# Two units of a latent attention moved into the tail of the state space layer before it

**Trace summary.** How to read it: one execution, slowest core, us unless ns; L and a number is a source line. 1 busy time by engine, 2 the same in 40 slices (tenths; PEclk the granted TensorE clock), 3 DMA queues, 4 the chain that set the end, 5 groups by cost and what they waited for, 6 DMA issues and landing times. The chain is left out here.

```text
span 4000.2 us, 57432 instructions
## 1 busy us (share of the span) xinstructions
PE 3640.9 (91%) x19890; PEld 2557.8 (64%) x19890; DVE 3057.2 (76%) x7071; ACT 2285.9 (57%) x5546; POOL 1405.8 (35%) x896
## 2 busy tenths in 40 slices
PE   6888988999899989999999998788899889989998
PEld 2334334344566778997888896555566568746877
DVE  7999989999787667667888886678577785565776
ACT  7576776776565532223555457678677652254446
POOL 4989888999100000001333323377321200030000
PEclk8988999999999999999999999889999999989999
DMA  4555555667531000000000001000000000100000
GB/s 146 159 153 161 172 154 172 190 180 236 184 89 45 28 24 27 27 11 16 1 1 1 1 1 44 16 1 1 13 2 2 21 25 1 47 0 23 1 1 22
DMA packets 145017, 240.34 MB, mean 60 GB/s; under 512 B 23400, under 2 KB 67696, under 8 KB 142040
## 3 DMA queue, kind: packets, MB, share of 16 engines
q1 hardware_dynamic: 114051, 212.75, 17.4%
q10 hardware_dynamic: 30676, 23.93, 1.8%
HBM read 210.08 MB, written 26.54 MB: 59 GB/s over the span
## 5 line engine op out<-in xcount | busy, mean ns | idle before, releaser
L1315 DVE TENSOR_TENSOR_SCAN db<-PS,db 128x512 f32<-128x512 f32 x512 | 591.7, 1205 | 46.2 <-ACT PS L1280 33.2
L209 PE MATMUL PS<-db,cst 128*128 128x512 f32 x1024 | 500.7, 629 | 25.3 <-DVE db L1320 25.3
L216 PE MATMUL PS<-cst,p 128*128 128x128 f32 (+1 forms) x2880 | 397.5, 284 | 50.0 <-DVE pt L3557 14.4
L2288 POOL TENSOR_TENSOR rb<-rb,tb 128x512 f32<-128x512 f32 x32 | 42.9, 1342 | 1089.4 <-DVE tb L2283 1089.4
L216 PEld LDWEIGHTS PS<-cst,p 128*128 128x128 f32 (+1 forms) x2880 | 333.0, 148 | 124.3 <-issue 58.6
L209 PEld LDWEIGHTS PS<-db,cst 128*128 128x128 f32 x1024 | 202.4, 202 | 288.5 <-issue 236.7
L209 PE MATMUL PS<-xnT,W 128*128 128x256 f32 (+2 forms) x880 | 324.7, 511 | 44.2 <-ACT gate L1112 15.3
L1261 POOL TENSOR_TENSOR db<-W,b 128x1024 f32<-128x1024 f32 x128 | 307.5, 2429 | 60.3 <-DVE W L1197 45.7
L1261 POOL TENSOR_TENSOR db<-du,b 128x1024 f32<-128x1024 f32 x128 | 304.9, 2408 | 40.0 <-PE PS L209 38.5
L209 PEld LDWEIGHTS PS<-xnT,W 128*128 128x128 f32 (+1 forms) x880 | 169.3, 198 | 172.6 <-issue 114.1
L2139 ACT ACTIVATE W<-PS,W 128x512 f32<-128x512 f32 x144 | 98.7, 689 | 288.7 <-PE PS L209 270.9
(11 more groups left out here) (476 smaller groups left out, 8462.9 us busy)
## 6 DMA issues: line engine op xcount, KB each, us to landing
b<-bc_rows SPq DMA_DIRECT2D x256, 256.0 KB, 3.8
c<-bc_rows SPq DMA_DIRECT2D x256, 256.0 KB, 4.0
qk<-fore_qk SPq DMA_DIRECT2D x48, 294.5 KB, 2.9
fore_qk<-W ACTq DMA_DIRECT2D x48, 256.0 KB, 3.5
W<-in_we SPq DMA_DIRECT2D x9, 1024.0 KB, 5.0
W<-in_w SPq DMA_DIRECT2D x50, 128.0 KB, 3.9
fore_v<-W ACTq DMA_DIRECT2D x24, 256.0 KB, 3.4
v<-fore_v SPq DMA_DIRECT2D x6, 1024.0 KB
```

Of the source, the lines that this page charges most:

```text
L209: ins = T.matmul(out, l, r, start=first and i == 0, stop=last and i == len(pairs) - 1)
L216: ins = T.transpose(bank[0:m, c:c + r], s, ident[0:r, 0:r])
L1315: V.tensor_tensor_scan(db[:, f, r], self.ring.PS[:, self.BANKS[x % 3], r], db[:, f, r], 0.0, ALU.mult, ALU.add).then_inc(self.sc.sem, 1)
L2288: e.eng.tensor_tensor(self.rb[t % 2], self.rb[t % 2], self.tb[t % len(self.tb)], ALU.add).then_inc(self.rg.sem, 1)
```

**Timings so far.**

- median of 3 executions: 4000.73 us (3993.58 to 4006.89)
- the profiled execution: 4001.98 us, its span 4000.2 us
- mean granted TensorE clock: 0.955
- busy: PE 3640.9 us (91%), DVE 3057.2 (76%), ACT 2285.9 (57%), POOL 1405.8 (35%)
- last scan of layer 0 begins: 1020.9 us

**Reference program.**

```python
x = x + _L0_attn_ref(_layernorm(x), ...)      # layer 0: bidirectional state space scan, D_INNER 512, 16 states
x = x + _L0_xattn_ref(ctx_1024, _layernorm(x), ...)   # layer 1: latent attention

# layer 0
dA, dBu = jnp.exp(delta[..., None] * A), delta[..., None] * Bm[:, :, None, :] * u[..., None]
h = dA_t * h + dBu_t ; y = jnp.einsum('bdn,bn->bd', h, C_t)     # forward and backward in time, then gate and W_out

# layer 1: 16 heads of 64; latents are the normalised x (256 rows), the keys are 77 context rows and the latents
q = latents @ Wq ; k, v = split(concat(context, latents) @ Wkv)
softmax(q k^T / 8) v @ Wout
```

**Patch.** Layer 1's loop begins at step 2. Its units 0 and 1 are done by layer 0's code: on PE the scores of unit 0 in two halves, ahead of the sums of steps 255 and 256, and those of unit 1 behind the last sum; on DVE the maxima of unit 0 ahead of the last gate product, the maxima of unit 1 and the normalisation of unit 0 behind it, the normalisation of unit 1 between the second and third addition to X; on ACT the exponentials of both behind the last decay. For this the four reserved PSUM banks go back to the ring one by one, as soon as PE has passed the second-last unit's sums in program order, each with its own last reader. The tiles p0, p1 and sm of layer 1 are placed first, over tiles of layer 0 that are no longer read; the q and k tile lies behind them. The loads of q and k wait each for what was stored for it, those from the third on also for the end of the decays and of GpSimd's products; the load of the first batch's values is issued when the last sum is done, instead of behind the layer's entry. The sums of the units 253 and 254 are both done at step 255, and only that of 255 at step 256. The fourth chunk's norm starts in step 4 of layer 1's loop instead of step 0.

```diff
+    def back_each(self, freed):
+
+        assert sorted(j for j, _ in freed) == sorted(j for j, _ in self.kept)
+        for j, token in freed:
+            self.freed[j] = (token,)
+            self.free.append(j)
+
     def back(self, freed):
...
         self.nxt.early, self.nxt.brisk = {0: 83, 1: 147, 2: 204}, (2,)
-        self.nxt.late, self.nxt.dense = {3: -1}, True
+        self.nxt.late, self.nxt.dense = {3: 3}, True
         self.fore = Fore(E, mine[:, offsets(SPEC[0])[1]:WREG], self.todo)
...
+        if t >= self.NU - 1:
+            return [t - 2, t - 1] if t < self.NU else [t - 1]
         return ([t - 3] if t >= 3 and self.on_pool(t - 3) else []) + ([t - 1] if t and not self.on_pool(t - 1) else [])
...
             self.fore.pe(e, i, self.nxt)
+            if i - 2 == self.NU - 1:
+                self.ring.back_each(self.last_reads())
+                self.after.pe_scores(e, 0, (0,))
+            elif i - 2 == self.NU:
+                self.after.pe_scores(e, 0, (1,))
             if 0 <= i - 2 <= self.NU:
                 self.pe_tail(e, i - 2)
+        self.after.pe_scores(e, 1)
         for t in range(12, 16):
...
             self.ring.release(("x", 0, t), self.x(t + 1))
-        self.ring.back(self.made(self.NU - 1))
+
+    def last_reads(self):
+
+        n = 2 * self.NU
+        return [(self.BANKS[x % 3], self.sc(x + 1)) for x in range(n - 3, n)] + [
+            (self.CBANKS[0], self.made(self.NU - 1))]
...
                    self.fore.act)
+        for u in range(self.after.BEFORE):
+            self.after.act_exp(e, u)
...
                    self.nothing)
+        self.after.dve_max(e, 1)
+        self.after.dve_norm(e, 0)
         for j in range(4):
             self.dve_to_x(e, 12 + j)
+            if j == 1:
+                self.after.dve_norm(e, 1)
...
         if i == self.NU:
+            self.after.dve_max(e, 0)
             self.dve_y(e, 7)
...
+    def head_stored(self, f):
+
+        first, last = (self.of_block[self.blocks.index(x)] for x in (("kc", 0, f - f % 2), ("qk", 0, f)))
+        return [self.sent[self.at[o]](self.nth_at(o) + 1) for o in (*range(*first), *range(*last))]
+
     def sp(self, e, step, norm):
...
-    NK = 333
+    NK, BEFORE = 333, 2
...
         inner = 128 * F
+        self.begin = self.BEFORE if self.many else 0
         self.inner, self.NU = inner, NB * F
...
         self.nq, self.nv = (1, 2) if self.many else (2, 3)
+        self.p, self.sm = [], []
         if self.many:
-            self.ahead = 4096 // (S + self.NK)
+            self.p = [split(E.tile(f"p{i}_{n}", 4 * 336), 4) for i in range(2)]
+            self.sm = [E.tile(f"sm{i}_{n}", 12) for i in range(6)]
+            self.ahead = F
             self.qk = split(E.tile("qk_1", F * (S + self.NK)), F)
...
         self.v = [split(E.tile(f"v{i}_{n}", 3 * inner), 3) for i in range(self.nv)]
-        self.p = [split(E.tile(f"p{i}_{n}", 4 * 336), 4) for i in range(3)]
+        self.p += [split(E.tile(f"p{i}_{n}", 4 * 336), 4) for i in range(len(self.p), 3)]
         self.pt = [E.tile(f"pt{i}_{n}", 1536) for i in range(2)]
-        self.sm = [E.tile(f"sm{i}_{n}", 12) for i in range(6)]
+        self.sm += [E.tile(f"sm{i}_{n}", 12) for i in range(len(self.sm), 6)]
         self.ot = [split(E.tile(f"ot{i}_{n}", F * S), F) for i in range(1 if self.many else 2)]
...
-        for token in self.fore.stored():
-            e.wait_ge(*token)
+        M = self.prev
         for u in range(self.ahead):
+            if u == self.BEFORE:
+                e.wait_ge(*M.aa(2 * M.NU))
+                e.wait_ge(*M.gb(M.NU))
+            for token in self.fore.head_stored(u):
+                e.wait_ge(*token)
             self.sp_heads(e, u)
+        for token in self.fore.stored():
+            e.wait_ge(*token)
+        e.wait_ge(*M.ys(M.NU))
+        self.sp_values(e, 0)
...
                 self.sp_heads(e, u)
-            if u == 1:
-                self.sp_values(e, 0)
-            elif u == 7:
+            if u == 7:
                 self.E.load_weights(e, self.n)
...
         self.enter(e)
-        for s in range(self.NU + 6):
+        for s in range(self.begin, self.NU + 6):
             self.inn.pe(e, s, self.inn.late)
...
         self.enter(e)
-        for s in range(self.NU + 6):
+        for s in range(self.begin, self.NU + 6):
             self.inn.act(e, s, self.inn.late)
...
             V.tensor_scalar(self.pen, self.mu.bitcast(U8), -1.0, 1e30, ALU.add, ALU.mult).then_inc(self.pent.sem, 1)
-        for s in range(self.NU + 6):
+        for s in range(self.begin, self.NU + 6):
             self.inn.dve(e, s, self.inn.late)
...
                     self.dve_piece(e, b, i)
-            if 0 <= s - 1 < self.NU:
+            if self.begin <= s - 1 < self.NU:
                 self.dve_norm(e, s - 1)
...
-    def pe_scores(self, e, u):
+    def pe_scores(self, e, u, halves=(0, 1)):
         T, NK = e.eng, self.NK
...
         q, k = self.q[b % self.nq], self.k[b % self.nq]
-        for it in range(2):
+        for it in halves:
             banks = [self.ring.take(e, ("s", self.n, u, 2 * it + h), self.ex(4 * u + 2 * it + h + 1)) for h in range(2)]
```

More of the change, by code:

```diff
@@ L1626, in sp_ahead @@
     def sp_ahead(self, e):
+        M = self.prev
+        for u in range(self.ahead):
+            if u == self.BEFORE:
[3 more added lines that the diff above has]
+                e.wait_ge(*token)
+            self.sp_heads(e, u)
         for token in self.fore.stored():
             e.wait_ge(*token)
-        for u in range(self.ahead):
-            self.sp_heads(e, u)
+        e.wait_ge(*M.ys(M.NU))
+        self.sp_values(e, 0)
     def sp_all(self, e):
```

**Forecast.** The prediction took ScalarE to bound layer 1's opening: 16 us won before unit 4 minus 6 us given back to the norm is 10 us, so 3991 us, with 3981 to 4000 in eight cases of ten.

**Outcome.** Run time stayed within half a per cent, down by 0.2%.

Twenty executions of each kernel: 3991.6 us median after (3978.23 to 4004.74) against 4000.34 us before (3988.39 to 4015.09). The ratio is 0.998, with a 95% interval of 0.997 to 0.9989, so the change gains 4.4 to 12 us, 8 us at the ratio, 8.7 us by the medians. The profiled execution of after took 3993.47 us, its span 3991.6 us; that of before had a span of 4000.2 us.

The account below looks back on a forecast made before the run.

Parts of the forecast that it names:

- The opening is bound by ScalarE, not by TensorE: Layer 1's opening, 1036.05 to 1058.10: ScalarE is busy for 17.93 of 18 us, while TensorE has gaps.
- The layer before ends 1 to 2 us sooner: Layer 0's tail: reordered scores and sums save 1 to 2 us, so layer 1 starts at about 1034.7.
- Unit 4 starts 16 us sooner: Layer 1's opening: TensorE has about 7.4 us of work before unit 4's scores, which start near 1042, 16 us earlier.
- About 6 us are given back in the steps 4 to 8: Layer 1, steps 4 to 8: ScalarE needs 27 us with the norm against 21.15; about 6 us are lost.
- Saved transfers change nothing: Layer 1's loads: heads and values land in time, so saved transfers change nothing.
- The strongest way to the other side: Layer 1, steps 2 to 8: short waits hold TensorE at 1.2 GHz, 30 us more, 4020 us; slower given 0.05.

**Why the prediction was right, and where a step of it was not.**

The forecast was 3991 us, 10 us less than before; it took 3991.6 us, 8.7 us less. The path was in the main the forecast one, but that the total came within 1 us is partly luck, as the gain is known only to 4.4 to 12 us. The main cause is that layer 1's opening was bound by ScalarE, and the change takes work and waiting away from ScalarE there: from layer 1's first scores to the start of its unit 8 it took 38.97 us before and 30.80 us after, of which 5.2 us are less busy time of ScalarE (about 4.1 of them the exponentials of the two moved units) and 3.0 us less idle time. With the fourth chunk's norm started four steps later and no unit moved, the same stretch took 35.15 us. So by the traces the late norm accounts for 3.8 us and the two moved units for 4.4 us on top of it. With the units moved and the norm started in the first step of layer 1's loop, it took 31.62 us: the units are worth 7.4 us without the late norm, and the two gains overlap.

Step by step:

- **The opening is bound by ScalarE, not by TensorE.** Right: 20.07 of 22.05 us busy before, while TensorE had gaps and a granted clock of 0.77. After the change TensorE has no gap from the entry to unit 4.
- **The layer before ends 1 to 2 us sooner**, because the scores of unit 0 fall into a wait and the sum of unit 253 leaves the last run of TensorE. Wrong: layer 1 entered at 1035.83 instead of 1036.05, and from the end of layer 0's last product on VectorE to the end of the last addition to X it took 12.5 us against 12.6. The sum did not leave the run, it went to its front: the run began 1.18 us sooner (1018.69 against 1019.87), but its first eight records took 5.40 us, mostly at the lower level (1.2 GHz instead of 2.4), where they took 3.70 with the clock full, and the second half of unit 0's scores then held TensorE for 0.76 us ahead of the last sum. So the sums ended only 0.2 us sooner. At full clock there is nothing to win either, since the last sum starts as soon as VectorE's last product is there, give or take 0.2 us: the tail took 11.05 us with the old order of sums (the kernel before with the late norm alone) and 11.05 us with the new one (the whole change with the norm spread over sixteen steps). What made the tail 12.5 us long is the clock, and neither the order of the sums nor the added scores moved it.
- **Unit 4 starts 16 us sooner**, 7.4 us after the entry. 15.3 us measured (1042.84 against 1058.10), 7.0 us after the entry; what lacks is the missing earlier end of layer 0.
- **About 6 us are given back in the steps 4 to 8**, since the norm's 11.3 us on ScalarE exceed its slack of about 1 us a unit and the next scores wait for the exponentials to free their banks. Right in mechanism and near in size: the four units took 23.79 us instead of 16.92, 6.9 us, of which about 1.3 are a stretch of TensorE at the lower clock (the last of these units took 7.35 us, and 6.03 where the clock was full). With the norm moved to the steps 12 to 16 the units 4 to 8 took 16.91 us and the units 12 to 16 lost 6.7 us, so the loss follows the norm. Without the square roots, and so without the four table loads, the loss was 4.1 us, and with the norm spread over sixteen steps 3.8 us, both with the clock full; this is to be held against about 5.6 us at full clock, not against 6.9 (with the same norm and the clock full, the four units lost 6.3 us with no unit moved and 6.0 with one). In both ScalarE had time to spare. The prediction named ScalarE alone, and that is the part it lacked: without the loads VectorE was full (20.39 of 21.00 us) and ScalarE waited for it. The norm's statistics and scales are 4.2 us on an engine that has 0.2 us left in each steady unit of 4.23 us (busy for 16.21 of the 16.91 us of four). That they are all of what then remained is an inference from these sums; no run left them out.
- **Saved transfers change nothing.** With the norm at the steps 12 to 16, the units 4 to 8 kept their steady pace with the DMA engines busy at 0.87, so no unit there waited for data. That the earlier load of the first values is worth nothing by itself was not tried.
- **The strongest way to the other side**, TensorE at 1.2 GHz through the first units, did not come: the clock was 1.00 from the entry to unit 4 and 0.93 from there to unit 8. The smaller part of it, one unit lengthened by 1.3 us, did.

What the prediction did not see is that the late norm is worth something without the moved units. It had priced the norm only as work that comes back. In the kernel before, ScalarE idled for 17.4 us until the norm's statistics were there, then took a root and two table loads ahead of the first exponential, which so began 4.8 us after the first scores; with the late norm it began after 1.5 us. How much of the 3.8 us is this and how much is TensorE's clock, 0.77 before and full in that run, stays open. In the kernel before, ScalarE was busy for 17.93 of the 18 us from 1040 to 1058, so the lower clock hardly held it up there; but TensorE's last run before unit 4, without a gap, has a set of transposes of 2.69 us that takes 1.53 at full clock, which can have cost up to 1.2 us (an estimate).

The Trainium skill ("ScalarE: Activation LUTs", section "What ACT_TABLE_LOAD costs") gives about 1.28 us for the load and about 1.38 us more for a drain at every switch to a different set, an estimate of 10.6 us for four. The load took 1.28 us here too; the exponential began 0.02 us after its end (load from 1045.64, exponential at 1046.94), so no drain shows in this stream, and the measurement decides: four loads are 5.1 us.

**What to carry to other kernels.**

When a layer starts with its chain empty, look for the engine that is full in the opening, and let it do the first units' work while it idles in the layer before; what counts is the time to the first steady unit, minus what the shifted side work takes from the units it now runs beside. Side work that has to fit beside a saturated pipeline costs what exceeds the slack of each engine in each unit, so put it in small portions and sum it for every engine: here spreading the same norm over sixteen steps gave back 3.8 us instead of 6.9, of which 1.3 were the clock's, and the rest is about what the second engine had to do. Starting an engine's queue earlier is worth nothing where the last item in it waits for another engine's product. And a stretch at the lower clock (1.3 us in one unit, 1.5 us in the tail) is as large as what such experiments ask about, so compare two traces at the same granted clock.

**What the runs showed of the hardware.**

- The same tail of layer 0 took 11.05 us with the granted clock full (four runs) and 12.5 to 12.6 us with a stretch at the lower level in it, whatever the order of its matmuls; executions of the same layer 0 code had it or not.
- ScalarE's table switch between root and exponential was just its load: 1.28 us, with the next activation 0.02 us behind it.
- A loaded set of DMA engines (0.87 busy, 328 GB/s) left TensorE, VectorE and ScalarE at their steady 4.23 us a unit.
